# Gated experts in a latent-attention kernel: Silu from its own table, one VectorE product per pair of experts with the gate in it

**Profile.** One profiled execution on the slowest core, in us unless ns is written; L12 is line 12 of the kernel. 1 busy time (PEld: TensorE's weight loads), 2 busy tenths in 40 slices (PEclk: granted clock), 3 DMA queues, 4 the chain that ended last, 5 costly groups with the idle time before them and its releaser, 6 DMA issues.

```text
span 226.6 us, 3930 instructions; the slowest of 8 cores (223.9 to 226.6 us)
## 1 busy us (share of the span) xinstructions
PE 209.7 (93%) x1335; PEld 155.8 (69%) x1335; DVE 169.3 (75%) x441; ACT 145.9 (64%) x279; POOL 68.9 (30%) x92
## 2 busy tenths in 40 slices
PE   6869988999999999999999999999899789989995
PEld 2547767688787888887888888886564355564583
DVE  3596959668899799998898996976563756775644
ACT  3527747986689789999698897986255434162230
POOL 4151893399920446400755200000100400000200
PEclk9988999999999999999999999999999999999999
DMA  3999845000000000000570000000300000000000
GB/s 66 271 272 223 211 171 188 1 1 0 0 3 0 1 0 3 1 0 0 175 221 0 1 0 4 0 0 4 103 0 3 0 0 4 0 0 3 0 0 6
DMA packets 7090, 10.98 MB, mean 48 GB/s; under 512 B 768, under 2 KB 4512, under 8 KB 6944
## 3 DMA queue, kind: packets, MB, share of 16 engines
q1 hardware_dynamic: 6496, 9.98, 15.8%
q10 hardware_dynamic: 576, 0.77, 1.3%
HBM read 10.72 MB, written 0.03 MB: 47 GB/s over the span
## 4 chain that ended last, share of the span: by engine, by line
PE 72%; DVE 7%; ACT 6%; DMA 5%; issue 4%; POOL 3%; SPq 1%; DVEq 0%; ACTq 0%; POOLq 0%
PE ps_s L506 24%; PE ps_o L506 22%; PE mx L506 18%; PE setup L506 6%; DMA arena<-in_Wkv 5%; DVE probl L439 2%; POOL probl L439 1%; ACT wvo L1029 1%; ACT prob L1081 1%; ACT probh L1087 1%; PE setup L557 1%; DVE w2q L1280 1%; PE ps_s L661 1%; ACT arena L1201 1%; POOL arena L1800 1%
## 5 line engine op out<-in xcount | busy, mean ns | idle before, releaser
L1081 ACT ACTIVATE prob<-ps_s,maskb 128x512 f32<-128x512 f32 x68 | 46.9, 689 | 6.3 <-PE ps_s L506 3.7
L1087 ACT CAST probh<-prob 128x512 fp32r<-128x512 f32 x68 | 42.2, 621 | 10.2 <-PE ps_o L506 8.1
L1358 DVE CUSTOM_DVE_ANT_0 junk<-mx,maskrow 128x512 bf16<-128x512 f32 x64 | 41.8, 688 | 7.9 <-PE mx L506 7.8
L439 POOL TENSOR_TENSOR probl<-prob,probh 128x512 fp32r<-128x512 f32 x25 | 32.6, 1310 | 22.9 <-ACT probh L1087 22.9
L439 DVE TENSOR_TENSOR probl<-prob,probh 128x512 fp32r<-128x512 f32 x43 | 31.1, 728 | 6.4 <-ACT probh L1087 5.9
L506 PE MATMUL ps_s<-Ql,xTh 128*128 128x512 f32 x68 | 27.4, 403 | 0.6 <-ACT prob L1081 0.4
L506 PE MATMUL mx<-xTh,Qh 128*128 128x512 f32 (+1 forms) x80 | 26.7, 395 | 0.6 <-DVE mxs L1358 0.5
L506 PE MATMUL ps_s<-Qh,xTl 128*128 128x512 f32 x68 | 26.8, 394 | 0.0
L506 PE MATMUL ps_s<-Qh,xTh 128*128 128x512 f32 x68 | 26.8, 394 | 0.0
L506 PE MATMUL ps_o<-probl,xh 128*128 128x512 f32 x64 | 26.2, 409 | 0.6 <-POOL probl L439 0.4
L506 PE MATMUL ps_o<-warm 128*128 128x512 bf16 x83 | 25.0, 403 | 1.4 <-POOL warm L1754 1.4
(11 more groups left out here) (342 smaller groups left out, 362.6 us busy)
## 6 DMA issues: line engine op xcount, KB each, us to landing
w2q<-in_w SPq DMA_DIRECT2D x1, 1152.0 KB, 16.1
xf<-in_ctx SPq DMA_DIRECT2D x2, 512.0 KB, 8.9
xf<-in_ctxT SPq DMA_DIRECT2D x1, 1024.0 KB, 4.9
wkT<-in_ctx SPq DMA_DIRECT2D x1, 1024.0 KB, 6.5
wsq<-in_squares SPq DMA_DIRECT2D x1, 648.0 KB, 10.3
prob<-in_swiglu_out SPq DMA_DIRECT2D x1, 576.0 KB, 4.4
arena<-in_Wkv SPq DMA_DIRECT2D x1, 512.0 KB, 13.2
arena<-in_Wout SPq DMA_DIRECT2D x1, 512.0 KB, 13.8
```

The costliest lines, as they stand in the source:

```text
L439: eng.tensor_tensor(probl[:, n % 3, :], prob[:, n % 3, :], probh[:, n % 3, :].bitcast(F32), ALU.subtract).then_inc(s_pl[low_engine(n)], 1)
L1081: act.activation(prob[:, n % 3, :], ps_s[n % 2][:, :], ACT.Exp, bias=maskb[:, i:i + 1]).then_inc(s_exp, 1)
L1087: act.copy(probh[:, n % 3, :], prob[:, n % 3, :]).then_inc(s_ph, 1)
L1358: mx_done(dve.tensor_tensor_reduce(junk[:, MX_NUMBER[step] % MXB, :], mx[:, :], maskrow[:, 512 * c:512 * c + 512], 1.0, -3.0e38, ALU.add, ...
```

**Starting point.**

| what | value |
|---|---|
| measured time of the kernel, median of three | 230.07 us |
| span of the profiled execution, core 2 | 226.6 us |
| spans of the eight cores | 223.9 to 226.6 us |
| busy: TensorE, VectorE, ScalarE, GpSimd | 93%, 75%, 64%, 30% |
| stage "f": VectorE adds the last output of "a" | 174.01 us |
| router's exponential and its sum done (ScalarE) | 177.31 us |
| GpSimd's four instructions | 178.29 to 180.75 us |
| gates done, first product begins (VectorE) | 181.05 us |
| four gate diagonals (ScalarE) | 181.05 to 182.33 us |
| second group copied to SBUF (VectorE) | 183.08 to 183.50 us |
| last projections done (TensorE) | 184.48 us |
| result added (VectorE) | 184.59 us |

**Computes.**

```python
x = x + xattn(ctx, layernorm(x), mask)     # first attention, most of the time
x = x + attn(layernorm(x))                 # stage "a" of the kernel
x = x + ffn(layernorm(x))                  # stage "f", the change
x = x + cross_attention(layernorm(x), ctx) # stage "x"
x = x + encoder_block(layernorm(x))        # stage "e"
x = x + ternary_experts(layernorm(x))      # stage "g"

def ffn(x):                                # 128 columns, 8 experts of 128
    scores = softmax(x @ router_w)
    sel = top_k(scores + expert_bias, 2)
    swiglu = lambda e: (silu(x @ w1[e]) * (x @ w3[e])) @ w2[e]
    routed = sum(scores[e] * swiglu(e) for e in sel)
    return (silu(x @ sw1) * (x @ sw3)) @ sw2 + routed
```

**Change tried.** Silu comes from a table set of its own and is applied to the scaled gate projection by ScalarE; that set is loaded after the router's exponential, and the set with Exp and Tanh is loaded again after the stage's last copy. VectorE multiplies Silu, the up projection from PSUM and the gate of the pair in one instruction per pair of experts, five in all with the shared expert. TensorE turns the squares by plain transposes. The half-tanh form, the copies of the up projections, the gate diagonals and GpSimd's products are gone. Two warming multiplications replace four.

```diff
-            freed.update({f"f_h{i}": (f_u, i + 1), ...
+            freed.update({f"f_h{i}": (f_u, min(2 * i + 2, FU)), ...      # FU = E // 2 + 1
...
 TensorE
             turn(4, 5)
-            keep_warm(4)
+            keep_warm(2)
             for i in range(3):
                 tl = start(f"f_t{i}")
-                pe.wait_ge(f_u, i + 1)
                 if i == 2:
+                    pe.wait_ge(f_u, FU)
                     last = pe.transpose(tl[:, 0:R], W0[0:R, 4 * P:5 * P], ident[0:R, 0:R])
                 else:
                     for j in range(2):
                         n = 2 * i + j
-                        pe.wait_ge(f_diagonal, n + 1)
-                        last = mm(tl[:, P * j:P * j + P], W0[:, P * n:P * n + P], W1[:, 1024 + P * n:1024 + P * n + P])
+                        pe.wait_ge(f_u, n + 1)
+                        last = pe.transpose(tl[:, P * j:P * j + P], W0[:, P * n:P * n + P], ident)
                 full(last)
 ScalarE
+            def silu_set():
+                act.preload_act_table_set("silu_and_others")
...
             router("f_log", f_max, f_exp, lrs[:, 0:1])
-            act.wait_ge(f_scale, 1)
+            silu_set()
             for i in range(3):
                 tl = filled(act, f"f_h{i}")
                 rows, m = (R, P) if i == 2 else (P, 2 * P)
-                act.activation(W1[0:rows, 256 * i:256 * i + m], tl[0:rows, 0:m], ACT.Tanh, scale=scales[0:rows, 0:1]).then_inc(f_tanh, 1)
-                if i != 1:
-                    act.copy(W2[0:rows, 1024 + 256 * i:1024 + 256 * i + m], tl[0:rows, m:2 * m]).then_inc(f_up, 1)
-            act.wait_ge(f_gate, 2)
-            for n in range(E // 2):
-                act.mul(W1[:, 1024 + P * n:1024 + P * n + P], ident, sc8[:, 4, n:n + 1]).then_inc(f_diagonal, 1)
+                act.activation(W1[0:rows, 256 * i:256 * i + m], tl[0:rows, 0:m], ACT.Silu, scale=lrs[0:rows, 0:1]).then_inc(f_silu, 1)
             act.copy(W2[:, 0:256], filled(act, "f_t0")[:, 0:256]).then_inc(read["f_t0"], 1)
             act.copy(W2[:, R * E:R * E + R], filled(act, "f_t2")[:, 0:R]).then_inc(read["f_t2"], 1)
+            tanh_set()
             turn(4, 5)
 VectorE
-            dve.tensor_scalar(scales[:, 0:1], lrs[:, :], 0.5, None, ALU.mult).then_inc(f_scale, 1)
-            dve.wait_ge(f_scale, 1)
-            link(dve.tensor_tensor(scales[:, 1:2], scales[:, 0:1], lrs[:, :], ALU.mult))
...
-            for i in range(3):
-                rows, m = (R, P) if i == 2 else (P, 2 * P)
-                u, factor = W0[0:rows, 256 * i:256 * i + m], W1[0:rows, 256 * i:256 * i + m]
-                tl = filled(dve, f"f_h{i}")
-                if i == 1:
-                    dve.wait_ge(f_tanh, 2)
-                    link(dve.scalar_tensor_tensor(u, factor, 1.0, tl[:, 0:m], ALU.add, ALU.mult))
-                    dve.tensor_tensor(u, u, tl[:, m:2 * m], ALU.mult).then_inc(f_u, 1)
-                else:
-                    dve.wait_ge(f_factor, i // 2 + 1)
-                    if i == 0:
-                        dve.tensor_tensor(u, tl[:, 0:m], factor, ALU.mult).then_inc(f_u, 1)
-                    else:
-                        dve.scalar_tensor_tensor(u, tl[0:R, 0:m], scales[0:R, 1:2], factor, ALU.mult, ALU.mult).then_inc(f_u, 1)
+            link(ins)                     # ins: the second of the two gate products
+            for n in range(FU):
+                i, j = divmod(n, 2)
+                rows, m, gate = (P, 2 * P, sc8[:, 4, n:n + 1]) if n < E // 2 else (R, P, lrs[0:R, 0:1])
+                dve.wait_ge(f_silu, i + 1)
+                dve.scalar_tensor_tensor(W0[0:rows, P * n:P * n + P], W1[0:rows, P * n:P * n + P], gate,
+                                         filled(dve, f"f_h{i}")[0:rows, m + P * j:m + P * j + P], ALU.mult, ALU.mult).then_inc(f_u, 1)
             copy_out("f_t1", W2[:, 256:512], bank("f_t1")[:, 0:256])
 GpSimd
-                if which == LN_F:
-                    for i, rows, m in ((0, P, 2 * P), (2, R, P)):
-                        factor, up = W1[0:rows, 256 * i:256 * i + m], W2[0:rows, 1024 + 256 * i:1024 + 256 * i + m]
-                        pool.wait_ge(f_tanh, i + 1)
-                        pool.wait_ge(f_up, i // 2 + 1)
-                        link(pool.tensor_tensor(factor, factor, up, ALU.mult))
-                        pool.tensor_tensor(factor, factor, up, ALU.add).then_inc(f_factor, 1)
```

More of the change, by code:

```diff
@@ L39 @@
 FE = 2 * (E + 1)
+FU = E // 2 + 1
 HA = 16
@@ L307, in build @@
         negident = sb("negident", [R, R])
-        scales = sb("scales", [P, 2])
         tern = [sb("tern1", [P, 3, FE]), sb("tern2", [P, 3, E + 1])]
@@ L366, in build @@
         h_ready = sem("normalised_ready")
[L367 to L370, removed]
+        f_max, f_exp, f_silu, f_u = sem("f_negmax"), sem("f_exp"), sem("f_silu"), sem("f_weighted_products")
         x_max, x_exp = sem("x_negmax"), sem("x_exp")
@@ L382, in build @@
         for i in range(4):
-            freed.update({f"f_h{i}": (f_u, i + 1), f"x_s{i}": (x_exp, i + 1), f"g_h{i}": (g_u, i + 1)})
+            freed.update({f"f_h{i}": (f_u, min(2 * i + 2, FU)), f"x_s{i}": (x_exp, i + 1), f"g_h{i}": (g_u, i + 1)})
         def tile(k, i):
@@ L1544, in _ @@
             link(dve.scalar_tensor_tensor(sc8[:, 3, :], sc8[:, 1, :], st[:, 2:3], ebias[:, :], ALU.mult, ALU.add))
-            dve.tensor_tensor(st[:, 3:4], st[:, 2:3], scales[:, 1:2], ALU.mult)
+            dve.tensor_tensor(st[:, 3:4], st[:, 2:3], lrs[:, :], ALU.mult)
             link(dve.max(sc8[:, 4, :], sc8[:, 3, :]))
@@ L1552, in _ @@
                 rows = slice(R * par, R * par + R)
-                dve.scalar_tensor_tensor(sc8[rows, 4, 0:E // 2], sc8[rows, 5, par:E:2], st[rows, 3:4], sc8[rows, 1, par:E:2],
-                                         ALU.mult, ALU.mult).then_inc(f_gate, 1)
-            for i in range(3):
-                rows, m = (R, P) if i == 2 else (P, 2 * P)
-                u, factor = W0[0:rows, 256 * i:256 * i + m], W1[0:rows, 256 * i:256 * i + m]
-                tl = filled(dve, f"f_h{i}")
-                if i == 1:
-                    dve.wait_ge(f_tanh, 2)
-                    link(dve.scalar_tensor_tensor(u, factor, 1.0, tl[:, 0:m], ALU.add, ALU.mult))
-                    dve.tensor_tensor(u, u, tl[:, m:2 * m], ALU.mult).then_inc(f_u, 1)
-                else:
-                    dve.wait_ge(f_factor, i // 2 + 1)
-                    if i == 0:
-                        dve.tensor_tensor(u, tl[:, 0:m], factor, ALU.mult).then_inc(f_u, 1)
-                    else:
-                        dve.scalar_tensor_tensor(u, tl[0:R, 0:m], scales[0:R, 1:2], factor, ALU.mult, ALU.mult).then_inc(f_u, 1)
+                ins = dve.scalar_tensor_tensor(sc8[rows, 4, 0:E // 2], sc8[rows, 5, par:E:2], st[rows, 3:4], sc8[rows, 1, par:E:2],
+                                               ALU.mult, ALU.mult)
+            link(ins)
[5 more added lines that the diff above has]
+                                         filled(dve, f"f_h{i}")[0:rows, m + P * j:m + P * j + P], ALU.mult, ALU.mult).then_inc(f_u, 1)
             copy_out("f_t1", W2[:, 256:512], bank("f_t1")[:, 0:256])
```

**Estimate beforehand.** The expert stage was taken as latency-bound, a chain of short instructions between engines. Gates near 179.55 instead of 181.0 and the copy near 181.7 instead of 183.50 gave about 1.8 us, so 228.3 us, range 227.6 to 229.3.

**Outcome.** Faster: a run takes 1.0% less time than it did.

The changed kernel took 227.18 us (median of four runs, 226.39 to 227.58), the kernel before on the same chip 230.19 us; the ratio is 0.9899, 95% interval 0.9854 to 0.9943. On the level of the 230.07 us above, that ratio means 227.75 us. Measured once more beside other kernels the ratio was 0.9919, interval 0.9887 to 0.9951 (226.88 against 229.03 us). Two single runs of the later measurements, 249.53 and 251.16 us, in which the four cores of one die showed a granted clock of 0.82 to 0.88, are left out of the ratios.

What follows compares the result with a forecast made beforehand.

Steps and rivals of the forecast that it cites:

- The main cause: GpSimd held VectorE up: Expert stage's routing chain: without GpSimd's products the cast takes 0.17 us, compares about 0.2 each; gates near 179.55 instead of 181.0.
- The load is hidden: ScalarE after the router's exponential: one 1.28 us table load hides behind routing; first Silu at 178.6 to 179.1.
- The feared drain of another microsecond: At the table load: ScalarE draining for another microsecond would only halve the gain.
- Products, transposes, copy: After the gates: fifth product near 181.05, second group's transposes near 181.3, its 0.42 us copy near 181.7, before 183.50.
- The sum: Expert stage: all behind the second group's copy moves up unchanged, about 1.8 us gained.
- The rival: Routing's slow cast and compare belong to their place: gates still at 181.0, about 230.4 us; within 0.5% had chance 0.09.
- nearly all of the gain reaches the end: Stages behind the expert stage: no transfer or other engine holds them back, so nearly all of about 1.8 us remains.

**Why the prediction was right, and where it was loose.**

The forecast was 228.3 us from 230.07, a gain of about 1.8 us, by this chain: GpSimd slows VectorE's routing; without it the gates come 1.45 us earlier; the new table load for Silu hides behind the routing; five products, a transpose and a copy then end the stage's long part; nothing behind it takes the gain back.

- **The main cause: GpSimd held VectorE up.** This step held, and it is shown from both sides. In the kernel before, a 128x8 cast and a compare took 0.62 and 0.77 us while GpSimd multiplied; in the changed kernel 0.17 and 0.23 us. The gates moved from 3.70 to 2.23 us after the router's sum, 1.47 us against the 1.45 forecast. With GpSimd's products left out of the old kernel, and no other instruction changed, the stage fell from 10.58 to 9.18 us and the kernel took 226.69 us against 229.03. These stage times are those of cores at full clock; cores whose clock fell in the stage are told of in the last point. With the same four GpSimd instructions put into the changed kernel on spare data, the gates went back to 3.48 us and the stage from 8.67 to 9.92 us; moved some 2 us later, they cost nothing. The Trainium skill, "SBUF — State Buffer", section "Who interferes with whom", says that VectorE and GpSimd share one pair of SBUF ports as an exclusive lock, taken on VectorE's side by instructions in a two-port mode or with two SBUF inputs; the trace agrees: stalled instructions ended 0.02 to 0.03 us after GpSimd's, and products and copies that read PSUM were not stalled. Which of the stalled instructions runs in a two-port mode no run here shows.
- **The load is hidden.** It held, with little to spare. It took 1.28 us, Silu for the first two pairs was ready at 180.17 and the gates at 180.62. One more load ahead of Silu lengthened the stage by 0.90 us, from 8.67 to 9.57. The feared drain of another microsecond did not come: the load began 0.02 us after the sum and Silu 0.01 us after the load. The Trainium skill, "ScalarE: Activation LUTs", section "What ACT_TABLE_LOAD costs", gives 1.28 us for a load and about 1.38 us more of drain for each switch; the first figure is this trace's, the second did not appear at either end of the load here. The second load, 182.69 to 183.97, cost nothing: ScalarE's next urgent work came at 188.04.
- **Products, transposes, copy.** Forecast: 2.15 us from gates to the end of the copy; measured 180.62 to 182.62, 2.00 us. The new form of the products is the smaller share: with the diagonals put back, the stage took 9.01 us, so they were worth 0.34 us. With the 1.40 us of GpSimd's products that makes 1.74 of the 1.91 us; no run splits the other 0.17 us.
- **The sum.** 1.8 us forecast in the stage, 1.91 us measured in it on cores at full clock.
- **The rival.** That the slow instructions belonged to their place, for about 230.4 us, fell: the same instructions at the same place take 0.17 and 0.23 us when GpSimd is still. Its other half, that five products end 0.2 us later after the gates than the four instructions of before, did not come either: they end 1.41 us after the gates (182.03), those of before 1.51 us (182.52).
- **The loose step: "nearly all of the gain reaches the end".** The forecast read one core at full clock and took the slowest core as moving like it. The time of the kernel moved by 3.0 us in one comparison (227.18 us, which is 0.4 us below the lower edge of the range of 227.6 to 229.3, while the ratio of 0.9899 on 230.07 us gives 227.75, inside it). In the other it moved by 2.2 us by the medians and by 1.9 us by the ratio of 0.9919, and the mean span of each run's slowest core fell from 226.9 to 225.1 us, again 1.9 us. Cores whose granted clock averaged over 0.996 had a mean span of 224.5 us before and 222.7 us after in that comparison, 1.7 us apart. Intervals of 0.6 to 0.9% are as wide as the effect, and both contain 1.9 us of 230, which is 0.83%. That the excess of the first comparison is scatter, from how often TensorE's clock fell to its lower level on each core and where, is argued from the spans and not shown by a run of its own.
- **Left out of the forecast: cores whose clock falls in the stage.** Four of the eight cores in the profile of the kernel before had such a fall. Their stage took 10.14 to 10.35 us and not 10.58; in the changed kernel a core with such a fall took 9.44 to 9.45 us, a gain of 0.7 to 0.9 us. There GpSimd alone is not the cause: with its products left out of the old kernel such a core still took 10.15 to 10.16 us. With the diagonals put into the changed kernel it took 9.99 to 10.00 us, 0.55 us more, and with GpSimd's work put beside the routing 9.92 us, 0.47 us more. So there the gain needs both. That the kernel's time still moved by about the 1.9 us of a core at full clock is in part luck.

**What to carry to other kernels.**

Before VectorE is relieved by GpSimd, look at what VectorE does in SBUF at that moment: a short instruction on the path took as long as GpSimd's (0.77 instead of 0.23 us), though on the slowest core no instruction waited for the offloaded products themselves. Put such work where VectorE reads PSUM, as the run with the later start shows, or drop it. And a table load of 1.28 us is free where another engine's chain runs that long beside it; measure the slack by adding one more load.

**What the runs showed that was not expected.**

**The stall follows GpSimd to whatever comes next.** In the kernel before only four of eight cores had the slow cast. On the others TensorE's clock fell to its lower level some 2 us into the stage (granted clock 0.50 to 0.67 from 174 to 176 us), so ScalarE and GpSimd started later and the stall fell on later instructions. Core 7 of the kernel before, timeline:

```profile
175.92 0.17 DVE L1548 CAST idf<-idx 128x8 f32<-128x8 uint32 x1
...
176.66 1.59 DVE L1553 SCALAR_TENSOR_TENSOR sc<-sc,st 64x4 f32<-64x4 f32 x2
176.69 0.73 POOL L1800 TENSOR_TENSOR arena<-arena 128x256 f32<-128x256 f32 x1 [3.55 <-ACT arena L1198]
...
177.50 0.73 POOL L1801 TENSOR_TENSOR arena<-arena 128x256 f32<-128x256 f32 x1
```

Two gate products of 0.45 us took 1.59 us.

**A fall of the clock was free before and costs 0.78 us after.** In the kernel before, cores whose clock fell early in the stage passed it in 10.14 to 10.35 us, ahead of the 10.58 us of those at full clock, since GpSimd's start was delayed past part of the routing: their gates stand 3.19 to 3.44 us after the router's sum and not 3.70. In the changed kernel the core with such a fall took 9.45 us against 8.67. Its stretches (granted clock third from the end) and its timeline, core 1:

```profile
173.00:175.00 2.00, 1.94 (x7) 0.74 (x8) 0.94 (x6) 0.82 (x3) 0.00 (x0) 0.71 0.00 0
175.00:177.00 2.00, 2.00 (x7) 0.71 (x4) 1.74 (x11) 1.40 (x2) 0.00 (x0) 0.50 0.00 0
177.00:179.00 2.00, 2.00 (x13) 1.11 (x11) 1.34 (x5) 0.98 (x3) 0.00 (x0) 0.94 0.00 0
```

```profile
175.04 2.55 PE L503 MATMUL mx<-early,small 128*64 128x512 f32 x6
...
178.44 0.38 PE L850 MATMUL mx<-con,arena 128*128 128x128 f32 x2
```

The six projections took 2.55 us instead of 1.45, and TensorE turned its first square 2.04 us after the gates began (176.40) where core 7 needed 0.98 us (180.17 to 181.15).

With GpSimd's products left out of the kernel before, a fall cost 0.97 us: cores with one took 10.15 to 10.16 us against 9.18, no less than with GpSimd at work. Core 3 of that run, timeline (the router's sum ended at 175.48):

```profile
176.48 0.47 ACT L1196 ACTIVATE arena<-ps_s,scales 128x256 f32<-128x256 f32 x1 [1.00 <-PE ps_s L506]
...
178.08 0.78 ACT L1196 ACTIVATE arena<-mx,scales 128x256 f32<-128x256 f32 x2 [0.86 <-PE mx L506]
...
178.90 1.28 ACT L1201 ACTIVATE arena<-con,sc 128x128 f32<-128x128 f32 x4
```

The gates are done at 177.79, but ScalarE's tanh waits for the slow projections, and the gate diagonals behind it start 3.42 us after the sum. They start 3.42 us after it on core 1 of the kernel before too (175.16 to 178.58), with GpSimd at work. So with the old form of the products, where the clock falls, the slow projections and the tanh behind them hold the diagonals back as long as the late gates do, and leaving GpSimd out gains little by itself.

**Late gates with short warming went with falls of the clock.** With GpSimd's work back and only two warming multiplications, TensorE idled 1.71 us ahead of its first turn on six cores, and its clock fell after it on four of them; the mean granted clock over the compared runs was 0.990 against 0.995 for the kernel before beside it. In the changed kernel that idle time is 0.47 us. In the kernel before, with four warming multiplications and gates as late, TensorE idled 1.56 to 1.57 us on the four cores at full clock, and the clock of none of them fell after it. No run puts four warming multiplications beside the late gates in the changed kernel, so that the shorter warming is the cause is not shown.
